# Sixteen-head attention: the inverse softmax sums are widened on VectorE instead of GpSimd

### Which function is being tuned?

```python
q, k, v = heads(xn @ Wq), heads(kv @ Wk), heads(kv @ Wv)   # 16 heads of 8
scores = einsum('bhqd,bhkd->bhqk', q, k) * 8 ** -0.5
out = softmax(scores) @ v                                  # per head
x = x + merge(out) @ Wo + bo
```

### Which lines change?

GpSimd's `widen` goes. VectorE gets one of its own: right behind the reciprocal it waits for that to be written, and for the transposition of the previous `wide_r`, and copies the 16 inverses, each eight times, into `wide_r`. Behind it comes the copy of the second half of the turned exponentials, as before. The readers of `wide_r` and their waits stay as they are.

```diff
--- before.py
+++ after.py
@@ -340,19 +340,11 @@
                     keys = bcast_mid(qk[:, b % 3, P:2 * P], 4)
                     pool.tensor_tensor(Kexp[:, b % 2, :, :], keys, bcast_in(C.km4, P), ALU.mult).then_inc(kexp_done, 1)
 
-                def widen(b):
-                    wait(pool, r_done, b + 1)
-                    wait(pool, rt_mm, b)
-                    pool.tensor_scalar(wide_r[:, :].rearrange("p (h e) -> p h e", e=8), bcast_in(den[:, b % 2, :], 8),
-                                       1.0, None, ALU.mult).then_inc(wide_done, 1)
-
                 def drain(b):
                     wait(pool, x_done, b + 1)
                     pool.tensor_tensor(tile_of(sink, b), tile_of(sink, b), tile_of(dest, b), ALU.add)
 
                 def step(b):
-                    if span(b - 1):
-                        widen(b - 1)
                     if span(b + 2):
                         spread(b + 2)
                     if span(b + 4):
@@ -458,6 +450,12 @@
                     wait(dve, exp_done, 2 * b + 2)
                     nc.vector.reciprocal(den[:, b % 2, :], den[:, b % 2, :]).then_inc(r_done, 1)
 
+                def widen(b):
+                    wait(dve, r_done, b + 1)
+                    wait(dve, rt_mm, b)
+                    nc.vector.tensor_copy(wide_r[:, :].rearrange("p (h e) -> p h e", e=8),
+                                          bcast_in(den[:, b % 2, :], 8)).then_inc(wide_done, 1)
+
                 def copy_v(b):
                     wait(dve, qk_done, b + 1)
                     wait(dve, pv_mm, b - 3)
@@ -484,6 +482,7 @@
                         less_max(b, 1)
                     if span(b - 1):
                         invert(b - 1)
+                        widen(b - 1)
                         copy_turned(b - 1, 1)
                     if span(b - 2):
                         add(b - 2)
```

### What does the profiler show before the change?

The page is one execution under the profiler, slowest core; times in us unless marked ns, Lnnn a source line. Parts: engine busy times, 40 slices in busy tenths (PEclk is TensorE's granted clock), DMA queues, the critical chain, the costliest instruction groups (busy, mean ns, idle before and its releaser), DMA issues. The chain is left out here.

```text
span 4233.0 us, 89327 instructions
## 1 busy us (share of the span) xinstructions
PE 3449.1 (81%) x29719; PEld 2584.8 (61%) x29719; DVE 2658.1 (63%) x5553; ACT 2436.0 (58%) x9629; POOL 2069.3 (49%) x2553
## 2 busy tenths in 40 slices
PE   7979969968879899995498978786999958597276
PEld 5646635557768678884375656454788835365276
DVE  5857759956757666665796867333666537787212
ACT  5959934434424367773146952343878848497154
POOL 3534349968954333332174520654666527353443
PEclk8979989989989899997698979898999979798588
DMA  7013310010000000000000020234000015300077
GB/s 99 2 25 51 43 29 1 1 50 1 1 32 2 2 6 5 4 4 5 3 3 12 12 79 31 73 82 57 20 20 19 16 52 174 51 2 2 32 265 248
DMA packets 325682, 171.08 MB, mean 40 GB/s; under 512 B 213081, under 2 KB 301416, under 8 KB 323990
## 3 DMA queue, kind: packets, MB, share of 16 engines
q1 hardware_dynamic: 311718, 138.68, 12.7%
q0 software_dynamic: 13568, 27.36, 2.8%
HBM read 131.36 MB, written 37.23 MB: 40 GB/s over the span
## 5 line engine op out<-in xcount | busy, mean ns | idle before, releaser
L2070 POOL TENSOR_TENSOR l1x_Sx<-l1x_Sx,l1x_sm 128x512 f32<-128x512 f32 x128 | 133.0, 1039 | 291.5 <-DVE l1x_sm L2245 291.5
L3344 POOL DMA_INDIRECT l2f_b_xb<-l2f_tokens,l2f_inv x160 | 154.1, 963 | 217.9 <-issue 149.7
L2329 ACT ACTIVATE l1x_Sx<-l1x_Sx,l1x_nmx 128x128 f32<-128x128 f32 x512 | 199.3, 394 | 34.0 <-DVE l1x_nmx L2239 34.0
L2329 ACT ACTIVATE l3a_Sx<-l3a_Sx,l3a_nmx 128x128 f32<-128x128 f32 x512 | 199.3, 395 | 32.9 <-DVE l3a_nmx L2239 32.8
L2070 POOL TENSOR_TENSOR l3a_Sx<-l3a_Sx,l3a_sm 128x512 f32<-128x512 f32 x128 | 133.3, 1042 | 168.1 <-DVE l3a_sm L2245 166.5
L1065 PEld LDWEIGHTS l0f_acc<-l0f_d_xk,l0f_d_Z 128*128 128x128 f32 x1024 | 124.7, 191 | 113.7 <-POOL l0f_d_Z L1033 112.7
L512 ACT ACTIVATE l2x_Pr<-l2x_S,l2x_nmx 128x128 f32<-128x128 f32 x512 | 183.1, 419 | 0.5 <-DVE l2x_nmx L448 0.5
L949 ACT ACTIVATE l0x_Pr<-l0x_S,l0x_nmx 128x128 f32<-128x128 f32 x512 | 181.0, 402 | 3.5 <-DVE l0x_nmx L866 2.6
L512 ACT ACTIVATE l0a_Pr<-l0a_S,l0a_nmx 128x128 f32<-128x128 f32 x512 | 182.0, 402 | 0.6 <-DVE l0a_nmx L448 0.5
L512 ACT ACTIVATE l3f_Pr<-l3f_S,l3f_nmx 128x128 f32<-128x128 f32 x512 | 182.2, 405 | 0.0
L1348 POOL TENSOR_TENSOR l0f_c_Z<-l0f_c_Z,l0f_c_shiftT 128x1024 f32<-128x1024 f32 x64 | 149.2, 2365 | 51.9 <-ACT l0f_c_shiftT L1286 51.9
(11 more groups left out here) (714 smaller groups left out, 11801.4 us busy)
## 6 DMA issues: line engine op xcount, KB each, us to landing
l3f_b_W<-in_l3f_we SPq DMA_DIRECT2D x72, 514.0 KB
l3x_Mb<-l3x_dram_max SPq DMA_DIRECT2D x32, 512.0 KB, 4.7
l2f_results<-l2f_b_ys SPq DMA_DIRECT2D x40, 256.0 KB
l2f_W<-in_l2f_w SPq DMA_DIRECT2D x1, 6144.0 KB
l3f_sorted<-l3f_blank SPq DMA_DIRECT2D x1, 4680.0 KB
l3f_b_xb<-l3f_sorted SPq DMA_DIRECT2D x18, 260.0 KB
l0f_ew<-in_l0f_ew SPq DMA_DIRECT2D x1, 4096.0 KB
l3f_o_y<-l3f_results SPq DMA_DIRECT2D x8, 512.0 KB
```

The source lines that it names most:

```text
L2070: pool.tensor_tensor(quad(Sx, s, q), quad(Sx, s, q), bcast_in(sm[:, s, 4 * q:4 * q + 4], P), ALU.mult).then_inc(w_done, 1)
L2329: ins = nc.scalar.activation(Sx[:, s, h, :], Sx[:, s, h, :], ACT.Exp, bias=nmx[:, s, h:h + 1], accum_out=sm[:, s, h:h + 1])
L3344: pool.indirect_dma_start(xb[:, j % 16, :], None, rows[:, :], bass.IndirectOffsetOnAxis(inv[:, j:j + 1], 0), bounds_check=None).then_inc(x ...
```

### How fast was the old version?

| stage | stretch, us | PE busy | VectorE busy | ScalarE busy | GpSimd busy | PE clock |
|---|---|---|---|---|---|---|
| l0a | 58 to 267 | 197.00 | 178.88 | 194.93 | 100.69 | 0.99 |
| l2x | 2278 to 2488 | 197.47 | 179.09 | 198.65 | 100.74 | 0.99 |
| l3f | 3674 to 3887 | 198.94 | 178.83 | 203.71 | 113.32 | 0.99 |

### What happened to the run time?

Change in run time: +0.27%.

The change makes the kernel a little slower: 4239.02 us, the median of 36 runs, against 4230.47 us of the kernel before on the same chips. The two medians are 8.6 us apart. The ratio of the runs, which goes with an interval, is 1.0027, with 95% limits of 1.0019 and 1.0035, so about 11 us, between 8 and 15. One of the 36 runs of the kernel before took 6478.91 us, which the median hardly feels. The profiled execution took 4243.7 us, with a span of 4241.9 us.

What follows compares the result with a forecast made beforehand. The prediction took ScalarE to bound all three stages. To 4233 us it added 13 (12 for l0a and l2x, 1 for l3f), less a little for steps the slack covers: 4244 us, range 4231 to 4258.

Steps and rivals of the forecast that it cites:

- GpSimd's relief gives back nothing: GpSimd's widening ends before the transposition that reads it starts, so taking 0.54 us from GpSimd gains nothing.
- The shift of 0.26 to 0.33 us: On VectorE, waiting for the reciprocal and then widening was to move the copy and the addition later by this much.
- The slack of 0.06 to 0.16 us: Delay of VectorE's addition that costs nothing: 0.22 us before TensorE's transposition, less what a signal to TensorE takes.
- 12 us for the first two stages: In l0a and l2x, shift beyond the slack idles ScalarE about 0.19 us more per sequence, over 62 sequences.
- The premise that ScalarE never idles: ScalarE was taken to bound all three stages, with no idle time ahead of its exponentials in l2x.
- 1 us for the last stage: In l3f the gap from addition to transposition is 0.38 us, absorbing almost all the shift; 1 us was added.
- The room on VectorE: VectorE waits about 0.45 us for scores per sequence, so it has room as such for the added work.

### Why was the prediction right?

The prediction was a slowdown of 11 us, to 4244 us, because VectorE's addition would come too late for a transposition on TensorE and ScalarE would wait for that. Measured were 4239.02 us against 4230.47, a loss of about 11 us (8 to 15). The mechanism holds; the size in the three stages was about a quarter too small, 13 us where they lost 17.8 (15 by the interval that repeats). That 11 met 11 is in part luck: the stages lost more than was put in, and the whole program showed less than the stages.

In what follows a stage's stretch runs from its first to its last transposition of the widened sums, 31 sequences apart, and its interval is the median time from one of these transpositions to the next.

**The main cause.** With the widening between the reciprocal and the copy of the turned exponentials, VectorE adds the previous sequence to its destination 0.32 us later. The transposition of the widened sums waits for that addition, because both use one PSUM bank, and ScalarE's copy of the transposed sums follows directly, ahead of five of its exponentials. The next scores wait for these exponentials, VectorE's maxima for the scores, and the reciprocal comes behind the maxima: so the addition stands in a loop that closes once per sequence. Before, this loop was shorter than what bounded each stage (intervals of 6.56, 6.59 and 6.73 us); the added 0.32 us make it the longest, and the interval is 6.79 us in all three. The stretches took 630.1 us instead of 612.3. A spare copy put at that place on VectorE, while GpSimd went on widening, gave the same loss (628.9 us, interval 6.78), and two copies there made the interval 6.92. With the addition and its projection moved ahead, the widening on VectorE cost nothing (621.6 us with it, 622.7 without). In the layer-0 attention, where the change had cost 0.22 us per sequence, nothing else can have hidden more than 0.05 of that: the interval was 6.61 us with it and 6.62 without, against 6.56 in the kernel before.

**GpSimd's relief gives back nothing: right.** GpSimd had been done 0.85 us before the transposition started. Leaving its 96 widenings in place, beside VectorE's, made the three stages no slower than taking them away.

**The shift of 0.26 to 0.33 us: right, but not by its terms.** It was 0.32. The terms given, 0.24 for the reciprocal and 0.14 for the widening less the 0.16 at which the copy had started, make 0.22. What the sum left out was 0.04 us from the end of the reciprocal to the start of the widening, and 0.06 by which the large copy then took longer (1.22 us instead of 1.16). With only the wait for the reciprocal added the shift was 0.19, so more than half of it was not the widening but that the next instruction could no longer start under the reciprocal's tail.

**The slack of 0.06 to 0.16 us: right.** The gap between the addition's end and the transposition had been 0.22 us in the first two stages, and the weights are now loaded 0.12 us behind the addition's end, which leaves 0.10. By the intervals 0.10 us went uncharged in the layer-0 attention and 0.13 in the layer-2 cross-attention, with a wait alone, with one copy and with two.

**12 us for the first two stages: somewhat low.** They lost 7.9 and 6.3 us, 14.2 in all. By the intervals they lost 0.22 and 0.20 us per sequence, where 0.19 was put in, which makes 13 us. One more us is the last interval of the layer-0 attention, 6.45 us instead of 5.40; with two copies on VectorE it was 5.40 again, so it is not a price of the widening. The premise that ScalarE never idles held in the layer-2 stage but not here: ScalarE idled 0.11 us ahead of the copy of the transposed sums before the change, and 0.33 after it.

**1 us for the last stage: too low.** It lost 3.6 us. Its gap between addition and transposition was 0.38 us, of which the signal takes 0.12; a shift of 0.32 leaves 0.06 us per sequence, 2 us, and the interval rose by just that, from 6.73 to 6.79. I had counted less of that than there was. The rest lies at the end of the stage: the last interval was 6.49 us instead of 5.40, which the spare copy did not show (5.40), the two ahead of it no longer shortened (6.79 instead of 6.49 and 6.47), and one in the middle was 7.08.

**The room on VectorE did not matter: right.** It idled 0.4 to 0.5 us per sequence ahead of the maxima before, and about 0.4 with the change and with two copies. That idle time is a link of the loop itself: VectorE waits there for scores that wait for exponentials that the late addition has held up. It can't absorb the delay.

**17.8 us in the stages, 11 in the whole.** The two profiles differ by 8.9 us in span, not by 17.8. The rest of the program, the same code in every kernel, took 3620.7 us in the profile before and 3611.8 after. In the six experiments it took from 3600.9 to 3624.6 us, the shortest in a run whose mean granted clock of TensorE was 0.901 and the longest at 0.896. So one pair of profiles can't carry a difference of 9 us outside the stages. Over many runs that should average out. By the repeated interval the stages lost 15.1 us, which is at the upper limit of the measured 8 to 15. In five of the six experiments the stages' loss lies within the limits of the ratio (for the spare copy 16.6 us, with 10 to 19 by the ratio); for two copies on VectorE it does not, 28 us in the stages and 32 to 45 by the ratio, and why is open.

### What carries over to other kernels?

Where an instruction is put on an engine counts for more than how full the engine is. Before moving work, look at what stands behind it in that engine's order and follow each of those to its reader, until the chain comes back to where it began: here the addition had 0.10 to 0.27 us to spare, depending on what else bounded the stage, and every sequence paid what went beyond. Idle time on the engine is no reserve when it is itself a wait in that loop. A dependent instruction directly behind its producer on the same engine costs the overlap that an independent one would have had (0.19 us here, more than the 0.13 of the widening itself), so leave something unrelated between them, and then look at what the other engine that reads and writes SBUF is doing at the new place.

### What did the runs show of the hardware that was not expected?

GpSimd's operation on SBUF tiles held up VectorE's copy of 128x128 between SBUF tiles when it had started first. With the widening moved behind the large copy, it took 0.21 us in the two stages where it started ahead of GpSimd's spreading of the keys, and 0.89 us (median of 32) in the layer-0 attention, where GpSimd had started 0.23 us before: it ended 0.08 us behind GpSimd's operation. The interval between sequences of that stage went from 6.56 to 7.28 us, 0.72 more, of which the 0.68 that the copy took longer is nearly all, and the stage took 224.2 us instead of 202.4. The other way round the price was small: where VectorE's copy started 0.01 us ahead, GpSimd's operation took 1.09 us instead of 1.04. The Trainium skill, page "SBUF — State Buffer", section "Who interferes with whom", states that a VectorE copy in a two-port mode and a GpSimd instruction block each other whole, and that the one that issues first wins. The case in which GpSimd came first agrees, by the 0.89 us; where VectorE came first its copy kept its 0.21 us, as the page has it, but GpSimd's operation grew by 0.05 us only. No view shows the mode of the copy. In the change as it was made the widening falls where GpSimd does nothing, and it took 0.23 us in all three stages.

On VectorE an independent instruction starts before the one ahead of it has ended: the copy started 0.16 us behind the start of a reciprocal of 0.24 us. With a wait for that reciprocal it started 0.28 us behind. The copy then took 1.22 us instead of 1.16, with GpSimd's widening beside it or without, so the 0.06 us do not come from GpSimd. Directly behind the reciprocal without a wait it was 1.16 again when the widening came later. The copy of the other half of the turned exponentials took 1.21 to 1.23 us in every kernel: 1.16 is the exception, seen only where the copy starts before the reciprocal has ended. A wait for the reciprocal costs these 0.06 us as well as the later start.
